# Expert stage of a fused block: rows turned by transposing DMAs, three down products into one set of PSUM columns, 39 blocks, hinted back edges

**Profiler page.** One profiled execution on the slowest core, in us unless ns is written; L12 is line 12 of the kernel. 1 busy time (PEld: TensorE's weight loads), 2 busy tenths in 40 slices (PEclk: granted clock), 3 DMA queues, 4 the chain that ended last, 5 costly groups with the idle time before them and its releaser, 6 DMA issues.

```text
span 616.0 us, 13333 instructions
## 1 busy us (share of the span) xinstructions
PE 419.8 (68%) x3066; PEld 343.1 (56%) x3067; DVE 475.4 (77%) x1028; ACT 360.8 (59%) x1083; POOL 276.4 (45%) x336
## 2 busy tenths in 40 slices
PE   0366603765877789774199989898858787777750
PEld 0122202433766678664078878787747676676640
DVE  5788777885878786874767778687859979999965
ACT  1255510485776775766477667776735666666560
POOL 5244421362577787587100000000047765676873
PEclk9999999895889985988589999999969868887985
DMA  9800005000112111113422222232261222122235
GB/s 269 332 1 0 0 1 168 7 26 22 39 65 64 58 61 68 55 62 104 136 70 71 71 89 80 68 102 68 78 183 52 67 64 55 47 64 60 51 47 140
DMA packets 49557, 47.16 MB, mean 77 GB/s; under 512 B 4241, under 2 KB 38689, under 8 KB 49537
## 3 DMA queue, kind: packets, MB, share of 16 engines
q1 hardware_dynamic: 44480, 37.20, 19.6%
q0 software_dynamic: 4352, 8.80, 5.4%
q10 hardware_dynamic: 704, 0.94, 0.5%
HBM read 29.42 MB, written 17.51 MB: 76 GB/s over the span
## 4 chain that ended last, share of the span: by engine, by line
PE 32%; DVE 18%; issue 17%; POOL 15%; ACT 7%; DMA 6%; ACTq 1%; POOLq 1%; DVEq 1%
POOL rows_by_expert L409 8%; PE bank L1264 6%; DMA hf<-results_by_expert,sidx 4%; POOL hf L419 3%; PE bank L1247 3%; PE bank L1249 3%; PE bank L1248 3%; PE bank L1265 3%; PE bank L1167 2%; PE bank L1236 2%; PE bank L1109 2%; ACT em L546 2%; POOL sx L404 1%; PE bank L1175 1%; PE bank L1111 1%
## 5 line engine op out<-in xcount | busy, mean ns | idle before, releaser
L419 POOL DMA_INDIRECT hf<-results_by_expert,sidx x68 | 71.1, 1046 | 199.0 <-DVE hh L1065 152.4
L409 POOL DMA_INDIRECT rows_by_expert<-sx,sidx x64 | 68.5, 1070 | 27.6 <-issue 14.6
L654 ACT ACTIVATE hf<-bank,bu 128x256 f32<-128x256 f32 x168 | 65.9, 474 | 18.2 <-PE bank L1249 11.6
L1175 PE MATMUL bank<-kqt 128*128 128x128 f32 x264 | 49.0, 345 | 18.2 <-ACT kqt L562 15.6
L1065 DVE TENSOR_TENSOR hh<-hf,hh 128x512 f16<-128x512 f32 x84 | 58.2, 692 | 2.9
L1264 PE MATMUL bank<-proj,hh 128*128 x320 | 59.5, 273 | 0.5 <-DVE hh L1065 0.4
L1063 DVE CAST hh<-hf 128x512 f16<-128x512 f32 x84 | 35.6, 424 | 29.1 <-ACT hf L654 29.1
L1265 PE MATMUL bank<-proj,hh 128*128 x320 | 57.2, 219 | 0.0
L1175 PEld LDWEIGHTS bank<-kqt 128*128 128x128 f32 x264 | 43.1, 248 | 23.7 <-ACT kqt L562 22.2
L1167 PE MATMUL bank<-ident,kq 128*128 128x128 f32 x264 | 39.4, 297 | 21.6 <-DVE kq L983 21.5
L967 DVE TENSOR_TENSOR kq<-bcn,rowp 128x512 f32<-128x512 f32 x66 | 47.1, 755 | 8.1 <-ACT bcn L552 7.1
(11 more groups left out here) (279 smaller groups left out, 1279.5 us busy)
## 6 DMA issues: line engine op xcount, KB each, us to landing
el<-ell_rows SPq DMA_DIRECT2D x36, 256.0 KB, 3.2
rows_by_expert<-cs SPq DMA_DIRECT2D x1, 5632.0 KB, 18.2
rp<-rows_by_expert SPq DMA_DIRECT2D x22, 256.0 KB, 2.9
results_by_expert<-kq SPq DMA_DIRECT2D x20, 256.0 KB, 3.0
x_all<-x SPq DMA_DIRECT2D x8, 256.0 KB, 8.1
proj<-x SPq DMA_DIRECT2D x8, 256.0 KB, 4.5
out<-cs SPq DMA_DIRECT2D x8, 256.0 KB, 2.5
hf<-results_by_expert,sidx POOLq DMA_INDIRECT x68, 2.6
```

Of the source, the lines that this page charges most:

```text
L409: pool.indirect_dma_start(xg_dram, bass.IndirectOffsetOnAxis(ap=sidx[:, j % 2, 2 * t + k:2 * t + k + 1], axis=0), sx[:, j % 2, t, :, :].re ...
L419: pool.indirect_dma_start(gb[par][:, t, k, :], None, yg_dram, bass.IndirectOffsetOnAxis(ap=sidx[:, par, 2 * t + k:2 * t + k + 1], axis=0)) ...
L654: g = sc.activation(hf[:, half, c * RB:(c + 1) * RB], up_banks[par][half][:, c * RB:(c + 1) * RB], ACT.Gelu, bias=bu[:, 2 * half + c:][:, ...
L1175: m = te.matmul(bank[4][:, h * P:(h + 1) * P], kqt[:, 0, h * P:(h + 1) * P], kqt[:, 1, h * P:(h + 1) * P], start=True, stop=True)
```

**Starting point.**

| | before |
|---|---|
| median of three runs | 617.85 us |
| span of the profiled execution | 616.0 us |
| TensorE busy (matmul) | 419.8 us, 68%, 3066 instructions |
| VectorE busy | 475.4 us, 77% |
| ScalarE busy | 360.8 us, 59% |
| GpSimd busy | 276.4 us, 45% |
| DMA, mean | 77 GB/s, 47.16 MB |
| chain that ended last | PE 32%, DVE 18%, issue 17%, POOL 15%, ACT 7%, DMA 6% |

**Task.**

```python
xn = layernorm(x)
x  = x + attn(xn) + ffn(xn)
# attn: projection, a chunked state-space recurrence, gate, projection out
# ffn:  8 experts (E), each row goes to the K = 2 with the largest logits
logits = einsum('bsd,ed->bse', xn, w_router)
top, idx = top_k(logits, 2);  r = softmax(top)
h = gelu(einsum('eud,bsd->bseu', w_up, xn) + b_up)      # U = 512
y = einsum('edu,bseu->bsed', w_down, h) + b_down
ffn = einsum('bskd,bsk->bsd', take(y, idx), r)
```

**Patch.** The rows of a block come into SBUF already turned, by two transposing DMAs (one for each half) into a ring of four block buffers; the transposes on TensorE and their copies on ScalarE are gone. In `down` each of the three products is 128 columns wide and goes into the same columns; two banks take turns, and one copy on ScalarE takes the result out. There are 39 blocks, the loop goes round nine times with four blocks in it, and the last three blocks stand behind it without up steps of their own past the end. All loops of the program get a hint on their back edge.

```diff
-XB = 2 * B * L // RB + NE
-XBPAD = XB + 4
+XB = 2 * B * L // RB + NE - 1
+XBPAD = XB + 1
...
+        def hinted(engine, first, last):
+            return nc.Fori(first, last, engines=(engine.engine,), hint_back_edge=True)
...
+        down_banks = (bank[1], bank[7])
...
-            for g in range(2):
-                sp.dma_start(xgb[:, 4 * g:4 * g + 4, :], xgv[g]).then_inc(S[f"xg_in{g}"], 16)
...
+            def load_rows(r, n):
+                src = xgv[n] if isinstance(n, int) else xgv[bass.ds(n, 1)].rearrange("o r c -> (o r) c")
+                if not (isinstance(n, int) and n < 4):
+                    sp.wait_ge(S["up_mm"], 2 * n - 6)
+                for q in range(2):
+                    sp.dma_start_transpose(xgt[:, r, q, :], src[:, q * P:(q + 1) * P]).then_inc(xg_in[r], 16)
+
+            def store_results(r, n):
+                dst = ygv[n] if isinstance(n, int) else ygv[bass.ds(n, 1)].rearrange("o p t d -> (o p) t d")
+                sp.wait_ge(S["y_copied"], n + 3)
+                sp.dma_start(dst, yb[:, 2 * r:2 * r + 2, :]).then_inc(y_out[r], 16)
+
+            for n in range(6):
+                load_rows(n % 4, n)
+            with hinted(sp, 0, (XB - 7) // 4) as i:
+                for k in range(4):
+                    load_rows((k + 2) % 4, i * 4 + (k + 6))
+                    store_results(k, i * 4 + k)
...
-            pool.wait_ge(S["h_lo"], 2 * (XB + 2))
+            pool.wait_ge(S["h_lo"], 2 * XB)
...
+            def results(k, n, rounds):
+                act.wait_ge(S["down_mm"], n + 3)
+                act.wait_ge(y_out[k], rounds * 16 + 1)
+                sc.copy(yb[:, 2 * k:2 * k + 2, :], down_banks[k % 2][:, 0:RB].rearrange("p (t n) -> p t n", t=2)).then_inc(S["y_copied"], 1)
...
-            with act.Fori(0, XB // 8) as i:
-                for k in range(8):
-                    copy_rows((k + 1) % 2, i * 8 + (k + 3))
...
+            with hinted(act, 0, (XB - 3) // 4) as i:
+                for k in range(4):
+                    at = bias_at(bass.ds(i * 4 + (k + 2), 1))
+                    results(k, i * 4 + k, i)
+                    gelus(k % 2, i * 4 + (k + 2), at)
...
+            with hinted(dve, 0, (XB - 3) // 4) as i:
+                for k in range(4):
+                    split_hidden(k % 2, i * 4 + (k + 2))
...
-                        te.matmul(bank[1][:, t * RB:(t + 1) * RB], h, w[:, bass.ds(e2, 2 * P)], start=(c == 0), stop=False)
-                        te.matmul(bank[1][:, t * RB:t * RB + P], l, w[:, bass.ds(e2, P)], start=False, stop=False)
-                    m = te.matmul(bank[1][:, t * RB:t * RB + P], sel[:, :], bd[:, bass.ds(e4, P)], start=False, stop=True)
+                        te.matmul(ps, h, w_hi, start=(c == 0), stop=False)
+                        te.matmul(ps, h, w_lo, start=False, stop=False)
+                        te.matmul(ps, l, w_hi, start=False, stop=False)
+                    m = te.matmul(ps, sel[:, :], bd[:, bass.ds(e4, P)], start=False, stop=True)
...
+            with hinted(pe, 0, (XB - 3) // 4) as i:
+                es = [expert(bass.ds(i * 4 + k, 1)) for k in range(2)]
+                for k in range(4):
+                    es.append(expert(bass.ds(i * 4 + (k + 2), 1)))
+                    down(k % 2, i * 4 + k, es[k])
+                    up((k + 2) % 4, i * 4 + (k + 2), es[k + 2], i + (k + 2) // 4)
+            es = [expert(slice(n, n + 1)) for n in range(XB - 3, XB)]
+            down(0, XB - 3, es[0])
+            up(2, XB - 1, es[2], XB // 4)
+            down(1, XB - 2, es[1])
+            down(0, XB - 1, es[2])
```

More of the change, by code:

```diff
@@ L157, in build @@
         assert (2 * NU + NE * P) * 2 <= BP1 * TB * NP1 * 4 and 4 * NU <= T * P * 4
-        xgb = rp[:, :, :].rearrange("p a n -> p (a n)").bitcast(F16).rearrange("p (b n) -> p b n", n=2 * P)
-        xgt = sx[:, :, :, :, :].rearrange("p a q t n -> p a q (t n)")
-        turned = bank[7][:, 0:RB].bitcast(F16)
+        xgt = rp[:, :, :].rearrange("p a n -> p (a n)").bitcast(F16).rearrange("p (r q n) -> p r q n", q=2, n=RB)
         hf = sb("hf", [P, 2, 2 * RB])
@@ L183, in build @@
             "inter_mm", "w_mm", "intra_mm", "st_decayed", "st_made", "y_a", "y_b", "y_c", "y_gated",
-            "yt_mm", "yt_copied", "out_mm", "out_copied", "out_sum", "stored", "iotas", "route", "rt_mm", "rt_exp", "xg_zeroed", "zeros", "staged", "xg_in0", "xg_in1",
-            "wx_hi", "wx_lo", "bd_in", "bd_made", "bu_in", "x_t", "xg_copied", "up_mm", "gelu", "h_hi", "h_lo",
-            "down_mm", "y_lo", "y_copied", "y_out0", "y_out1", "idx_made", "combine1", "combine2", "x_again", "x_added", "rows_made", "go", "primed", "rows_low", "ident_low")}
+            "yt_mm", "yt_copied", "out_mm", "out_copied", "out_sum", "stored", "iotas", "route", "rt_mm", "rt_exp", "xg_zeroed", "zeros", "staged",
+            "wx_hi", "wx_lo", "bd_in", "bd_made", "bu_in", "up_mm", "gelu", "h_hi", "h_lo",
+            "down_mm", "y_copied", "idx_made", "combine1", "combine2", "x_again", "x_added", "rows_made", "go", "primed", "rows_low", "ident_low")}
         scat = [sem(f"scat{n}") for n in range(2)]
         gath = [sem(f"gath{n}") for n in range(2)]
+        xg_in = [sem(f"xg_in{n}") for n in range(4)]
+        y_out = [sem(f"y_out{n}") for n in range(4)]
         x_in = [sem(f"x_in{n}") for n in range(B)]
@@ L236, in prefetch @@
             def prefetch(first, last):
-                with sp.Fori(first, last) as i:
+                with hinted(sp, first, last) as i:
                     for j in range(TB):
@@ L257, in _ @@
                 load_piece(n)
-            ygv = yg_dram.rearrange("(g t p) d -> g p t d", t=4, p=P)
-            xgv = xg_dram.rearrange("(g t p) d -> g p t d", t=4, p=P)
+            ygv = yg_dram.rearrange("(b t p) d -> b p t d", t=2, p=P)
+            xgv = xg_dram.rearrange("(b r) c -> b r c", r=RB)
             for k in range(2):
@@ L263, in _ @@
             sp.wait_ge(S["wx_lo"], 4)
-            for g in range(2):
-                sp.dma_start(xgb[:, 4 * g:4 * g + 4, :], xgv[g]).then_inc(S[f"xg_in{g}"], 16)
[L267 to L288, removed]
+            def load_rows(r, n):
[14 more added lines that the diff above has]
+                    store_results(k, i * 4 + k)
+            load_rows((XB - 1) % 4, XB - 1)
+            for n in range(XB - 7, XB):
+                store_results(n % 4, n)
             sp.wait_ge(S["down_mm"], XB + 2)
@@ L293, in _ @@
             prefetch(BP1, B)
-            with sp.Fori(0, B) as i:
+            with hinted(sp, 0, B) as i:
                 sp.wait_ge(S["out_sum"], i + 1)
@@ L303, in _ @@
             pl = nc.gpsimd
-            for name in ("xc_made", "y_out0", "y_out1"):
+            for name in ("xc_made", "gelu", "rows_low", "y_a"):
                 pool.sem_inc(S[name], 1)
-            for name in ("gelu", "y_copied", "rows_low", "y_a"):
-                pool.sem_inc(S[name], 1)
+            for r in range(4):
+                pool.sem_inc(y_out[r], 1)
+            pool.sem_inc(S["y_copied"], 2)
             pool.sem_inc(S["down_mm"], 2)
@@ L351, in _ @@
             pool.wait_ge(S["rows_in"], 16)
-            with pool.Fori(0, B) as i:
+            with hinted(pool, 0, B) as i:
                 pv = proj[:, bass.ds(i * (TB * NP1), TB * NP1)].rearrange("p (t n) -> p t n", t=TB)
@@ L361, in _ @@
             pool.wait_ge(S["small"], 24)
-            with pool.Fori(0, B // 2) as i:
+            with hinted(pool, 0, B // 2) as i:
                 for par in range(2):
@@ L378, in recurrence @@
             def recurrence(first, last, moves):
-                with pool.Fori(first, last) as i:
+                with hinted(pool, first, last) as i:
                     for j in range(TB):
@@ L450, in _ @@
             pl.tensor_tensor(bd[32:33, :], bds[32:33, :], bd[32:33, :], ALU.subtract).then_inc(S["bd_made"], 1)
-            for g in range(2):
-                pool.wait_ge(S[f"y_out{g}"], 16 * (XT // 8) + 1)
-            pool.wait_ge(S["h_lo"], 2 * (XB + 2))
+            for r in range(4):
+                pool.wait_ge(y_out[r], 16 * len(range(r, XB, 4)) + 1)
+            pool.wait_ge(S["h_lo"], 2 * XB)
             fetch_results(0, 0)
@@ L489, in project_out @@
                                   accum_out=ss[:, c, bass.ds(i * TB + j, 1)]).then_inc(S["sq_done"], 1)
-            with act.Fori(0, B) as i:
+            with hinted(act, 0, B) as i:
                 for j in range(TB):
@@ L535, in _ @@
             turns(1, 1)
-            with act.Fori(0, B // 2 - 1) as i:
+            with hinted(act, 0, B // 2 - 1) as i:
                 for par in range(2):
@@ L575, in recurrence @@
             def recurrence(first, last, moves):
-              with act.Fori(first, last) as i:
+              with hinted(act, first, last) as i:
                 for j in range(TB):
@@ L641, in _ @@
                 sc.copy(piece(n, 0), by_chunk(stage[n % NST])).then_inc(S["wx_hi"], 1)
-            def copy_rows(par, n):
-                act.wait_ge(S["x_t"], n + 1)
```

(76 more changed lines are left out.)

**Estimate beforehand.** The prediction took TensorE, through its products alone, to bound the expert stage. Its terms, 10 + 3 + 6 + 5 + 5 - 2 = 27 us saved, gave 591 us, with a range of 577 to 619 us.

**After the run.** Slower: a run takes 5.2% more time than it did.

The kernel after takes 648.48 us (644.35 to 650.44, 4 runs) against 617.26 us (four runs; the 617.85 us above is the median of the first three); the ratio is 1.0525, 95% interval 1.0457 to 1.0592.

What follows compares the result with a forecast made beforehand.

Steps and rivals of the forecast that it cites:

- the down step keeps its column count, only in narrower products, so I give it nothing.: Down step of the expert stage: same column count in narrower products, so no gain or loss, nothing credited.
- The hint: Back edges: nine hinted expert-loop edges at 3 us against five at about 8, 5 us gained; other loops 5 us more.
- The four transposes: TensorE's path in the expert stage: removing them saves 0.22 to 0.4 us a block, 10 us over 39 blocks.
- The spare up steps: End of the expert stage: they occupied two block periods between last real up step and gathers; removing them saves 6 us.
- One block less: Expert stage: one block fewer to process saves 3 us.
- The wait for the first transposed rows: Longer wait for the first transposed rows, a loss of 2 us set against the gains.
- The split of the hidden rows as the next limit: Expert stage: half an up step to VectorE's second subtraction takes some 3.3 us, so little beyond the transposes can be gained.
- The rival in which transposing DMAs deliver slowly: Expert stage: at 4 us a block it grows from about 133 to 156 us, kernel about 630; slower by over 2%: 0.17.

**Why the prediction was wrong.**

I forecast 591 us and faster; it is 648.5 us. The expert stage is bound by TensorE, before and after, and that part of the argument held, but I counted its products and not the instructions of its sequencer, the part that issues them. The main cause of the loss are two things that I had priced at nothing or as a gain: register instructions for the addresses of the narrow (128-column) down products, and the hints on the back edges. With the hints taken out first they give 16.0 us and wide products another 16.8; with wide products first these give 23.1 us and the hints 9.7. With both undone the kernel takes 615.7 us, as before the change.

**The step that failed: "the down step keeps its column count, only in narrower products, so I give it nothing."** The columns cost nothing more, but three products with three addresses need eight register instructions for the weights where two products with one shared address needed four. TensorE's sequencer issues them in between, and the first half of the step takes 1.17 us instead of 0.72 us. The step went from 1.43 to 1.87 us, and the 39 down steps take 72.1 us together, where with fixed weight addresses they take 55.2: 17 us. With plain edges, going back to wide products took the kernel from 632.5 to 615.7 us, 16.8 us; with the hints left in, fixing the weights' addresses and keeping every narrow product took it from 648.5 to 617.1 us. The second run shows that it isn't the width. It gives more than 17 us in part because it goes further than the kernel before, which had four of the eight instructions, and in part because of the clock: in the kernel after TensorE's granted clock falls from 1.00 (2.4 GHz) to 0.50 (1.2 GHz) after some of the gaps at the end of a round, where it had stood still for 2 us (from 353 to 356 us and from 370 to 373, for instance). The up step's products at the slow level start 0.21 us apart instead of 0.11, and such a round takes 16.2 to 16.3 us instead of 15.5; the four between the first and the last round make 3 us. With the addresses fixed the clock is 1.00 from 330 to 420 us, against 0.93 in the kernel after. The gap alone doesn't bring the fall: with plain edges and wide products TensorE stood still for 2.0 us at each edge of that stretch, too, and the clock was 1.00. No run holds the clock apart from the rest.

**The hint: 5 us forecast as a gain in the other loops, and nine hinted edges put at 3 us in all.** The sign was wrong. With the hint taken out of all loops and nothing else changed, the kernel took 632.5 us instead of 648.5, 16 us less; the kernel before with hints alone took 626.7 us, 9.8 us more than without. Ahead of the expert stage the price is plain: an iteration of the first loop is 8.1 us with the hint and 6.9 to 7.0 without, since VectorE's short loop gets a gap of 1.6 to 1.9 us just behind its edge. In the expert loop the gaps of TensorE after the nine rounds are 18.0 us with the hint and 15.7 without, not 3; before the change there were four, 6.7 us together. I had taken this gap for the price of the branch. The trace shows TensorE's sequencer at work in it: every round begins with three reads of an expert's number into a register, 2.2 us in all, one after the other (397.34 to 399.55 us in the kernel after, with TensorE still from its product at 397.50 to the one at 399.89). The hint did not shorten it: between two rounds the gap is 1.97 to 2.12 us with it and 1.75 to 1.83 without. No run removed the reads, so what they cost is read from the trace and not shown by a change.

The Trainium skill, "Runtime: NRT & Kernel Launch", section "Instruction fetch mechanics", says that a taken branch whose target is outside the window of two pages fetches it before the engine goes on. The gap of the expert loop is no sign of it, since the sequencer has its first read 0.51 us after the branch begins (396.83 and 397.34 us); whether such a fetch makes VectorE's gap in the first loop, and what the hint did to it, no trace here shows.

**The four transposes, "0.22 to 0.4 us a block", 10 us.** The size was right as a price on TensorE, but the gain was eaten by two terms that I left out. The loop was cut from eight to four blocks, so there are nine rounds with three reads at their start instead of five. And the queue of the transposing DMAs took 13.4 to 13.5 us for four blocks wherever it never waited, which leaves nothing to gain, as told below. With plain edges and wide products, that is with both losses undone, the kernel takes 615.7 us, a ratio of 0.9985 (0.9953 to 1.0018) to before. Four blocks take 13.5 us, against 13.2 us.

**The spare up steps, 6 us.** They are gone, but the end gains about 1 us: before, the gathers began 4.9 us after the last down step, and in the kernel after 4.1 us, since they now wait for ScalarE's copy and for the last store to land, 2.7 us. The two up steps on TensorE are worth some 2.6 us more at most, by my estimate from 1.31 us for one.

**One block less, 3 us,** can be seen in the stage alone: in that same kernel it takes 154.3 us against 157.7 before.

**The wait for the first transposed rows, minus 2 us,** didn't come: TensorE's idle time ahead of the stage is 17.2 us after and 17.1 before, and from the issue of the first rows' load to the first instruction of TensorE on them it is 4.6 us after and 5.5 before.

**The split of the hidden rows as the next limit, 3.3 us a block,** did not hold: with fixed weight addresses the blocks inside a round follow each other every 2.77 to 2.86 us.

**The rival in which transposing DMAs deliver slowly, 630 us,** had the right side but not the mechanism of this kernel: they land 2.3 us after their issue, and in the measured kernel their queue waited for TensorE. They are the next limit, though. With twelve blocks in a loop, plain edges and wide products, the kernel took 610.3 us and not the 603 us that six edges less should give, and four blocks in the later part of a round took 13.4 to 13.5 us, because two transposing DMAs and a store hold the queue for 3.4 us a block. Before the change a block with its share of the edge took 3.31 us. So on this one queue the transposing loads could not have made the steady pace of the stage faster. With fixed weight addresses TensorE did go faster for a while, four blocks in 12.9 to 13.2 us, on the rows that the queue had loaded ahead; from the issue of a block's load to its first product it was 7 us near the start and 3 to 4 at the end.

**What to carry to other kernels.**

Count a step's sequencer instructions as well as its columns: a product whose address is known only at run time brings an instruction of its own, and one wide product shares it where two narrow ones don't. A gap at a loop's edge need not be the branch: look at what the sequencer does in it. When work moves from a busy engine to a DMA queue, work out the queue's time for one round, issue by issue, and compare it with the round of the engine that is to be relieved. Cutting a loop body in half doubles what each round does at its start, and a hint for the back edge is to be timed loop by loop; on a short loop it can cost more than the edge.

**What the runs showed of the hardware.**

- A transposing DMA of 256 rows by 128 float16 numbers holds SyncE's queue for 1.10 to 1.9 us, 1.15 in the median; a plain load of four times the bytes held it for 0.38 us. The row of the kernel after for the line of these loads (count, ns least, median, most):

```profile
L274 SPq DMA_TRANSPOSE rp<-rows_by_expert x78: 1102/1154/1912, 307.1 to 453.8; - x78
```

  The Trainium skill, "Advanced Engine Details and Errata", section "X-Bar Transpose (TRN2)", calls transposing DMAs as fast as regular ones. From issue to landing the difference is small (2.3 us for 64 KB; plain, 2.9 us for a load of 256 KB and 1.8 for a store of 128 KB), but the time on the issuing queue does not agree: 1.15 against 0.38 us for one DMA. A block needs two, and one plain load brought two blocks, so for two blocks it is 4.6 against 0.38 us.
- Register instructions for addresses slow a stream of 128-column products from 0.055 to 0.09 us each on TensorE (13 products in 1.17 us against 0.72); the same number of them ahead of the 256-column products of an up step costs nothing (12 products in 1.31 us, 0.11 apart).
- Reading a number from SBUF into a register of TensorE takes 0.30 us, and 0.75 to 0.85 us with the register instructions behind it; three in a row leave TensorE without work for 1.6 to 2.1 us.
- Hinted back edges add 1.2 us to an iteration of 6.9 us of the first loop.
